# Layer 1's edge pass of a two-layer graph network: one-hots of odd chunks on ScalarE, the key inside its tile, the key column by one transfer

## The chip, the cores and the metric

The kernel runs on one core of a Trainium2 chip. The time is the device time of one execution in microseconds: before the change the median of three runs is 828.88 us (828.81 to 829.34). The five engines are called PE (matmul; PEld is its weight load), DVE (VectorE), ACT (ScalarE), POOL (GpSimd) and SP (SyncE, which here only starts transfers).

## The reference, cut to what matters

Two graph layers run one after the other on 625 nodes of 512 values and 10,000 edges. Each begins with a layer norm and a maximum with zero. Layer 0 is an attention layer over the edges with a feed-forward part. Layer 1, where the change lies, computes this (x is 625x512, C = F = 128, idx_i is the sorted destination, idx_j the source):

```
xs = x[:, :C] @ (W_in2f_s / np.sqrt(C))
xv = jnp.einsum('nci,cf->nfi', x[:, C:].reshape(n, C, 3), W_in2f_v) / np.sqrt(C)
sj = xs[idx_j]
vj = xv[idx_j]
u = r_ij / jnp.linalg.norm(r_ij, axis=-1, keepdims=True)
Yv = Y1_SCALE * u
o0a = sj * Y0
o0b = jnp.einsum('efi,ei->ef', vj, Yv) / np.sqrt(3.0)
s2 = jnp.stack([o0a, o0b], axis=-1).reshape(e, 2 * F)
v2 = jnp.stack([sj[:, :, None] * Yv[:, None, :], vj * Y0], axis=2)
h = shifted_softplus(f_ij @ Wf1 + bf1)
W = (h @ Wf2 + bf2) * rcut_ij[:, None]
m_s = s2 * W[:, :2 * F]
m_v = (v2.reshape(e, 2 * F, 3) * W[:, 2 * F:4 * F, None]).reshape(e, 6 * F)
agg = jax.ops.segment_sum(concatenate([m_s, m_v, ...]), idx_i, num_segments=n)
```

Small matrix products over `agg` follow. Of `agg` only the first 8 F columns are used, so each node collects eight rows of 128 values: one from `o0a`, three from `sj * Yv`, one from `o0b` and three from `vj * Y0`.

## The kernel before

**Tiles and chunks.** The nodes lie in 5 tiles of 128. The edges are sorted by destination tile into slots: the rows of a table in HBM, `slots_dram[1]`, with a head of 6 words (destination key, source index, three components of the unit vector, one unused) and 512 filter values, 518 words in all. 128 slots are a chunk, and all slots of a chunk have their destination in one tile. There are CH = 84 chunks.

**The edge pass** (about 606 to 762 us) goes over the 84 chunks once. For a chunk c:

- SP loads its 128 rows into one of 32 buffers, `w_buf(c)` (L530). From chunk 32 on it waits until the buffer's chunk is done.
- POOL copies the key column of the chunk into column c of `keys` (L641), and then starts the gather of the 128 source rows from `x_table` into one of 6 buffers (L644). From chunk 6 on the gather waits until chunk c-6 was last read, which `keep_vectors` (L1257) announces by `read_done`. Two gathers share a semaphore, so chunk c counts as landed when both gathers of its pair (c and c+1 for an even c) are.
- DVE multiplies filter and scalar part (L1268, announces `t_done`), adds the second and third term of the dot product (L1271, L1276), keeps two products of the chunk before for later (L1257), makes the one-hot matrix of the keys (L1248), and multiplies again (L1280). It waits for itself by semaphores: L1276 for L1271, and L1280 for L1276.
- ACT makes the first term of the dot product of the next chunk (`dot_first`, L827) and three products with the unit vector (L835), which wait for `t_done`. The buffer M of these products has three places, so `dot_first(c+3)` and L1268 of chunk c+3 wait until PE has finished chunk c.
- PE multiplies the one-hot with the products: a 512-column matmul (L1589) after `tu_done` (ACT's three) and `oh3_done` (the one-hot), a 256-column one (L1592) after L1280. Each is two matmul instructions in the trace, as the values are fp32. The sums stay in PSUM.

The one-hot before the change compares 0..127 plus the first row of the chunk's tile, `local[:, 1, c]`, with the key, so it takes two columns as scalars.

**The vector pass** (about 765 to 802 us) goes over the chunks again for the two kept products, with the one-hots made anew by DVE from `keys`, since the buffers of the chunks have been reused by then, and one 256-column product each on PE (L1602).

**Order.** Every engine's program is written out by hand, one block per engine, and the order in the block is the order of the engine. `link` makes an engine wait for its own last instruction. Loops are unrolled.

The change touches the head of the slots (`bucket`, in front of both layers), `filter_jobs` on ACT, the loads and gathers of SP and POOL, the loops of ACT, DVE and PE in the edge pass, and the one-hots of the vector pass.

## Time and profile before

| what | value |
|---|---|
| median of 3 runs | 828.88 us |
| the profiled execution's own time | 831.24 us |
| its span, first to last instruction | 829.5 us |
| mean granted PE clock | 0.973 |
| busy: PE, DVE, ACT, POOL | 689.9, 572.7, 310.1, 487.2 us |
| HBM read, written | 106.63 MB, 61.07 MB |

The profile is one execution, with every instruction's start and duration. It has a page with busy times, a chain of waits followed back from the end, and groups of instructions; the trace behind it can be asked for any stretch. A row of the timeline gives start, duration, engine, line, what is written and read with shapes, how often in a row, and in brackets the idle time of the engine just before with what ended it. Times are in us from the span's start. A duration is not the same as what an instruction costs its engine: two neighbours overlap where the second does not wait for the first, and the distance of their starts is then shorter than the duration.

### The profile page before, as it was taken

What the parts mean: (1) busy time and instruction counts of PE and PEld (TensorE: products, weight loads), DVE (VectorE), ACT (ScalarE), POOL (GpSimd) and SP (SyncE); (2) the same over time, 40 slices, a digit from 0 to 9 for tenths busy, and PEclk for the clock granted to TensorE, in tenths of its full rate; (3) what the DMA queues carried; (4) which work ended last, traced back from release to release, by engine and by line L of the source; (5) the groups of instructions that cost most, each with busy time, mean ns of one, the idle gap of its engine ahead of it and who ended that gap; (6) DMA issues with size and microseconds to landing.
All of it is one profiled execution on the core that took longest, in us unless ns stands there. A gap on an engine that the chain in (4) does not pass through costs nothing.

```text
span 829.5 us, 9956 instructions
## 1 busy us (share of the span) xinstructions
PE 689.9 (83%) x2807; PEld 399.0 (48%) x2807; DVE 572.7 (69%) x1549; ACT 310.1 (37%) x705; POOL 487.2 (59%) x564
## 2 busy tenths in 40 slices
PE   0199779499999969999896999999757777888996
PEld 0166444255555525555444776454324333433885
DVE  6932743587887578897679541534279999998864
ACT  0122754278778640000042112000046666775021
POOL 6777770777777537777645771632098998661000
PEclk9999999699999989999998999999889999999999
DMA  8300893456658979766688994825878888541001
GB/s 263 114 5 4 309 317 99 117 160 179 181 163 234 389 245 395 241 180 188 216 281 269 334 377 167 271 111 184 327 220 283 288 285 285 176 147 51 1 1 63
DMA packets 76535, 168.39 MB, mean 203 GB/s; under 512 B 15260, under 2 KB 18774, under 8 KB 75232
## 3 DMA queue, kind: packets, MB, share of 16 engines
q1 hardware_dynamic: 46736, 96.65, 34.6%
q0 software_dynamic: 26096, 69.23, 26.1%
q10 hardware_dynamic: 3650, 1.87, 0.8%
q8 instruction: 25, 0.41, 0.2%
q14 instruction: 28, 0.23, 0.1%
HBM read 106.63 MB, written 61.07 MB: 202 GB/s over the span
## 4 chain that ended last, share of the span: by engine, by line
PE 54%; DVE 17%; POOL 14%; ACT 6%; issue 5%; DMA 4%; ACTq 0%; DVEq 0%; SPq 0%; POOLq 0%
PE PS L1537 9%; PE PS L1559 8%; POOL ARENA L644 8%; PE PS L1501 7%; PE PS L1353 6%; PE PS L1384 4%; PE PS L1602 4%; PE PS L1409 2%; PE PS L1350 2%; POOL keys L641 2%; DMA s_table<-ARENA 2%; PE PS L1435 1%; PE PS L1432 1%; POOL ARENA L629 1%; DVE ARENA L1280 1%
## 5 line engine op out<-in xcount | busy, mean ns | idle before, releaser
L1589 PE MATMUL PS<-ARENA,O 128*128 128x512 f32 x168 | 92.8, 634 | 36.4 <-ACT ARENA L835 29.8
L608 POOL DMA_INDIRECT logit<-s_table,gidx x88 | 85.0, 965 | 44.8 <-issue 26.5
L1501 PE MATMUL PS<-ARENA,O 128*128 128x512 f32 x176 | 96.5, 641 | 2.7 <-DVE ARENA L1169 2.7
L596 POOL DMA_INDIRECT slots_dram<-BIG,pos x80 | 78.5, 981 | 28.6 <-issue 24.1
L1353 PE MATMUL PS<-wf,WO 128*125 128x512 f32 x160 | 83.5, 624 | 7.6 <-ACT WP L710 3.3
L1100 DVE TENSOR_REDUCE MAXIMA<-PS 128x8 f32<-128x1024 f32 x44 | 53.7, 1223 | 27.1 <-PE PS L1435 27.0
L1537 PE MATMUL PS<-BIG 128*128 128x320 f32 x256 | 70.9, 441 | 1.6 <-ACT BIG L792 1.6
L1559 PE MATMUL PS<-BIG,ARENA 128*128 128x512 f32 x160 | 70.3, 593 | 0.9 <-ACT ARENA L801 0.9
L644 POOL DMA_INDIRECT ARENA<-x_table,BIG x49 | 59.1, 1206 | 14.6 <-DVE BIG L1257 5.5
L1537 PEld LDWEIGHTS PS<-BIG 128*128 128x128 f32 x256 | 49.6, 194 | 22.8 <-ACT BIG L792 2.0
L629 POOL DMA_INDIRECT ARENA<-v_table,gidx x48 | 50.2, 1046 | 14.6 <-issue 11.9
L1589 PEld LDWEIGHTS PS<-ARENA,O 128*128 128x128 f32 x168 | 27.3, 192 | 61.5 <-issue 59.9
L1503 PEld LDWEIGHTS PS<-logit,O 128*128 128x128 f32 x176 | 33.8, 192 | 42.6 <-issue 42.6
L1592 PEld LDWEIGHTS PS<-ARENA,O 128*128 128x128 f32 x168 | 32.2, 192 | 40.9 <-issue 40.9
L1592 PE MATMUL PS<-ARENA,O 128*128 128x256 f32 x168 | 50.5, 383 | 0.0
L835 ACT ACTIVATE ARENA<-ARENA,BIG 128x128 f32<-128x128 f32 x147 | 47.8, 387 | 3.0 <-DVE ARENA L1268 2.7
L1559 PEld LDWEIGHTS PS<-BIG,ARENA 128*128 128x128 f32 x160 | 29.7, 190 | 35.3 <-issue 33.9
L789 ACT ACTIVATE BIG<-PS 128x512 f32<-128x512 f32 x5 | 2.9, 601 | 109.5 <-PE PS L1523 109.5
L1353 PEld LDWEIGHTS PS<-wf,WO 128*125 128x125 f32 x160 | 25.3, 189 | 26.1 <-issue 6.1
L1384 PE MATMUL PS<-BIG 128*128 128x320 f32 x128 | 36.8, 451 | 1.0 <-ACT BIG L680 1.0
L710 ACT ACTIVATE WP<-PS,rcut 125x512 f32<-125x512 f32 x41 | 28.4, 692 | 22.0 <-PE PS L1353 19.8
L1169 DVE TENSOR_TENSOR ARENA<-ARENA,logit 128x512 f32<-128x512 f32 x48 | 33.0, 687 | 3.7 <-DMA ARENA<-v_table,gidx 3.7
(337 smaller groups left out, 1538.8 us busy)
## 6 DMA issues: line engine op xcount, KB each, us to landing
BIG<-slots_dram SPq DMA_DIRECT2D x49, 259.0 KB, 4.6
w_table<-WP SPq DMA_DIRECT2D x41, 256.0 KB
w_table<-BIG SPq DMA_DIRECT2D x39, 256.0 KB
BIG<-in_L_gnn_W_dram SPq DMA_DIRECT2D x16, 256.0 KB, 4.5
ARENA<-w_table SPq DMA_DIRECT2D x16, 256.0 KB, 4.2
s_table<-ARENA SPq DMA_DIRECT2D x3, 1280.0 KB
WP<-w_table SPq DMA_DIRECT2D x15, 256.0 KB, 5.5
s_table<-ARENA SPq DMA_DIRECT2D x3, 1220.0 KB
```

The source lines that it names most:

```text
L596: pool.indirect_dma_start(out=slots_dram[0][:, :], out_offset=bass.IndirectOffsetOnAxis(ap=pos_all[:, 0, c:c + 1], axis=0), in_=packs[0][: ...
L608: pool.indirect_dma_start(out=logit[:, c, :], out_offset=None, in_=s_table[:, :], in_offset=bass.IndirectOffsetOnAxis(ap=gidx[:, 2, c:c + ...
L629: pool.indirect_dma_start(out=v_buf(c), out_offset=None, in_=v_table[:, :], in_offset=bass.IndirectOffsetOnAxis(ap=gidx[:, 0, c:c + 1], ax ...
L644: pool.indirect_dma_start(out=xg[:, c % XR, :, :].rearrange("p j f -> p (j f)"), out_offset=None, in_=x_table[:, :], in_offset=bass.Indire ...
L1100: dve.tensor_reduce(out=cmax[:, :, c], in_=pair(2 * (c % 2)).rearrange("p (h n) -> p h n", h=H), axis=X_AXIS, op=ALU.max).then_inc(S("max_ ...
L1353: ins = pe.matmul(bank[0:EP, :], hid[g % 2][:, j * EP:(j + 1) * EP], wf2[:, :], start=True, stop=True)
L1384: ins = pe.matmul(PS[:, QK_BANKS[n % 3] + a, 0:NH], wqkv[:, k, b * P:(b + 1) * P], ht[:, k, a * NH:(a + 1) * NH], start=(k == 0), stop=(k ...
L1501: pe.matmul(PS[:, ds(tile, 1), :].rearrange("p a n -> p (a n)"), O[:, m, :], msgs[:, m, :], start=False, stop=False)
L1537: ins = pe.matmul(PS[:, 4 + 2 * (f % 2) + a, 0:NH], w1[:, k, f * P:(f + 1) * P], ht[:, k, a * NH:(a + 1) * NH], start=(k == 0), stop=(k == ...
L1559: ins = pe.matmul(PS[:, t, :], gelu_t[:, f, t * P:(t + 1) * P], w2[:, f, :], start=(f == 0), stop=(f == FT - 1))
L1589: pe.matmul(scatter_bank(tile), O[:, c % 4, :], M[:, c % 3, 0:4, :].rearrange("p m f -> p (m f)"), start=False, stop=False)
L1592: pe.matmul(scatter_half(tile), O[:, c % 4, :], M[:, c % 3, 4:6, :].rearrange("p m f -> p (m f)"), start=False, stop=False).then_inc(S("ag ...
```

## The change

Five edits belong together.

1. The key stored in the head of a layer 1 slot becomes the destination within its tile (0 to 127) in place of the node number. Three DVE instructions in `bucket(1)` compute it, and the column of tile starts `local[:, 1, :]` with its one instruction goes.
2. The one-hot of DVE has one column as scalar in place of two.
3. In the edge pass the one-hots of odd chunks are made by ACT in two operations: the absolute distance |key - n| (`key_distance`), then max(0, 1 - distance) (`one_hot`). They are made two chunks ahead: `key_distance(c + 2)` stands after `dot_first(c + 1)` of an odd c, `one_hot(c + 2)` behind the three products of chunk c. PE waits on `oh3_act` for odd chunks and on `oh3_done` for even ones.
4. POOL's 84 copies into `keys` go. SP loads the whole column in one transfer of 128 x 84 single words behind the last chunk's load, and SP's loads don't wait on the copies any more.
5. In `filter_jobs` a semaphore of its own is replaced by the counter of ACT's chain; order and waits there stay.

```diff
@@ SP
                     sp.wait_ge(S("agg1_mm"), c - WR + 1)
-                    sp.wait_ge(S("keyed"), c - WR + 1)
                 sp.dma_start(w_buf(c), slots_dram[1][c * P:(c + 1) * P, :]).then_inc(S(f"w_in{c % WR // 8}"), 16)
+            sp.dma_start(keys[:, :], slots_dram[1][0:CH * P, 0:1].rearrange("(c p) w -> p (c w)", p=P),
+                         allow_slow_non_contiguous=True).then_inc(S("keyed"), 16)
@@ POOL
                 pool.wait_ge(*w_landed(c))
-                pool.tensor_copy(out=keys[:, c:c + 1], in_=w_buf(c)[:, 0:1]).then_inc(S("keyed"), 1)
                 if c >= XR:
@@ ACT
+            def key_distance(c):
+
+                act.wait_ge(*w_landed(c))
+                return link.mark(act.activation(O[:, c % 4, :], iota_n[:, :], ACT.Abs, bias=w_buf(c)[:, 0:1], scale=-1.0))
+
+            def one_hot(c, distance):
+
+                act.wait_ge(link.sem, distance)
+                act.activation(O[:, c % 4, :], O[:, c % 4, :], ACT.Relu, bias=1.0, scale=-1.0).then_inc(S("oh3_act"), 1)
+
+            distance = key_distance(1)
             dot_first(0)
+            one_hot(1, distance)
             for c in range(CH):
                 if c + 1 < CH:
                     dot_first(c + 1)
+                if c % 2 and c + 2 < CH:
+                    distance = key_distance(c + 2)
                 act.wait_ge(S("t_done"), c + 1)
                 for i in range(3):
                     ins = act.activation(M[:, c % 3, 1 + i, :], M[:, c % 3, 6, :], ACT.Copy, scale=unit(c, i))
                 ins.then_inc(S("tu_done"), 1)
+                if c % 2 and c + 2 < CH:
+                    one_hot(c + 2, distance)
@@ DVE, bucket(k)
-                dve.tensor_copy(out=pack[k][:, :, 0], in_=keyf[:, k, :])
+                if k == 0:
+                    dve.tensor_copy(out=pack[k][:, :, 0], in_=keyf[:, k, :])
+                else:
+                    link(dve.tensor_scalar(cum[:, 1, :].bitcast(I32), keyi[:, k, :], 7, None, ALU.arith_shift_right))
+                    link(dve.tensor_copy(out=cum[:, 2, :], in_=cum[:, 1, :].bitcast(I32)))
+                    dve.scalar_tensor_tensor(out=pack[k][:, :, 0], in0=cum[:, 2, :], scalar=float(-TW[k]), in1=keyf[:, k, :],
+                                             op0=ALU.mult, op1=ALU.add)
@@ DVE, chunk_tiles(k)
-                    dve.tensor_scalar(local[:, 1, :], tilef[:, 1, :], float(P), None, ALU.mult)
@@ DVE, edge pass and vector pass
-                dve.tensor_scalar(O[:, c % 4, :], iota_n[:, :], local[:, 1, c:c + 1], key, ALU.add, ALU.is_equal).then_inc(S("oh3_done"), 1)
+                dve.tensor_scalar(O[:, c % 4, :], iota_n[:, :], key, None, ALU.is_equal).then_inc(S("oh3_done"), 1)
...
-                one_hot(c, w_buf(c)[:, 0:1])
+                if c % 2 == 0:
+                    one_hot(c, w_buf(c)[:, 0:1])
...
-            dve.wait_ge(S("keyed"), CH)
+            dve.wait_ge(S("keyed"), 16)
@@ PE
-                pe.wait_ge(S("oh3_done"), c + 1)
+                pe.wait_ge(S("oh3_act" if c % 2 else "oh3_done"), c // 2 + 1)
```

On ACT, in the edge pass, before (chunks 2 to 4; the names HN and WO are homes of chunk buffers, ARENA holds the products and the gathered rows):

```order
329 L827 ACTIVATE ARENA<-ARENA,HN 128x128 [waits agg1_mm,x_in1]
330 L835 ACTIVATE ARENA<-ARENA,WO 128x128 [waits t_done]
331 L835 ACTIVATE ARENA<-ARENA,WO 128x128 x2
332 L827 ACTIVATE ARENA<-ARENA,HN 128x128 [waits agg1_mm,x_in2]
333 L835 ACTIVATE ARENA<-ARENA,HN 128x128 [waits t_done]
334 L835 ACTIVATE ARENA<-ARENA,HN 128x128 x2
335 L827 ACTIVATE ARENA<-ARENA,HN 128x128 [waits agg1_mm,x_in2]
```

And now (L832 is `dot_first`, L837 `key_distance`, L842 `one_hot`, L854 the three products):

```order
334 L832 ACTIVATE ARENA<-ARENA,HN 128x128 [waits agg1_mm,x_in1]
335 L854 ACTIVATE ARENA<-ARENA,WO 128x128 [waits t_done]
336 L854 ACTIVATE ARENA<-ARENA,WO 128x128 x2
337 L832 ACTIVATE ARENA<-ARENA,HN 128x128 [waits agg1_mm,x_in2]
338 L837 ACTIVATE O<-iota_n,HN 128x128 [waits w_in0]
339 L854 ACTIVATE ARENA<-ARENA,HN 128x128 [waits t_done]
340 L854 ACTIVATE ARENA<-ARENA,HN 128x128 x2
341 L842 ACTIVATE O<-O 128x128 [waits act_chain]
342 L832 ACTIVATE ARENA<-ARENA,HN 128x128 [waits agg1_mm,x_in2]
```

In the turn of an odd chunk two instructions are new: one between `dot_first`, which waits for PE, and the three products, one behind them. The turn of an even chunk is as it was.

On DVE, in the edge pass, before (two chunks from L1271 of the first on):

```order
832 L1271 SCALAR_TENSOR_TENSOR ARENA<-ARENA,HN 128x128 [waits dot_a]
833 L1257 TENSOR_TENSOR BIG<-ARENA,WO 128x256 [waits m_done]
834 L1276 SCALAR_TENSOR_TENSOR ARENA<-ARENA,HN 128x128 [waits dot]
835 L1248 TENSOR_SCALAR O<-iota_n,local,HN 128x128
836 L1280 TENSOR_TENSOR ARENA<-HN,ARENA 128x256 [waits dot]
837 L1268 TENSOR_TENSOR ARENA<-HN,ARENA 128x2x128 [waits agg1_mm,x_in2]
838 L1271 SCALAR_TENSOR_TENSOR ARENA<-ARENA,HN 128x128 [waits dot_a]
839 L1257 TENSOR_TENSOR BIG<-ARENA,HN 128x256 [waits m_done]
840 L1276 SCALAR_TENSOR_TENSOR ARENA<-ARENA,HN 128x128 [waits dot]
841 L1248 TENSOR_SCALAR O<-iota_n,local,HN 128x128
```

And now (L1302 is the third term of the dot product, L1307 the product behind it):

```order
832 L1297 SCALAR_TENSOR_TENSOR ARENA<-ARENA,HN 128x128 [waits dot_a]
833 L1283 TENSOR_TENSOR BIG<-ARENA,WO 128x256 [waits m_done]
834 L1302 SCALAR_TENSOR_TENSOR ARENA<-ARENA,HN 128x128 [waits dot]
835 L1307 TENSOR_TENSOR ARENA<-HN,ARENA 128x256 [waits dot]
836 L1294 TENSOR_TENSOR ARENA<-HN,ARENA 128x2x128 [waits agg1_mm,x_in2]
837 L1297 SCALAR_TENSOR_TENSOR ARENA<-ARENA,HN 128x128 [waits dot_a]
838 L1283 TENSOR_TENSOR BIG<-ARENA,HN 128x256 [waits m_done]
839 L1302 SCALAR_TENSOR_TENSOR ARENA<-ARENA,HN 128x128 [waits dot]
840 L1274 TENSOR_SCALAR O<-iota_n,HN 128x128
841 L1307 TENSOR_TENSOR ARENA<-HN,ARENA 128x256 [waits dot]
```

For an odd chunk the instruction that stood between the third term and the product that waits for it is gone.

## Rows read from the trace of the kernel before

**Rows 1.** The chain of waits, 606 to 705 us, by engine and line:

```profile
by line: POOL ARENA L644 66.5%; POOL keys L641 17.4%; issue 9.1%; DMA ARENA<-x_table,BIG 5.7%; DVE ARENA L1268 0.8%; DVE ARENA L1271 0.6%; DVE ARENA L1280 0.4%; DVE MAXIMA L1257 0.3%; DVE ARENA L1276 0.3%; DVE O L1248 0.1%
```

**Rows 2.** Busy time in windows: stretch, us, busy by engine, clock, DMA share, GB/s:

```profile
620.00:705.00 85.00, 64.55 (x183) 32.33 (x182) 83.19 (x274) 56.53 (x184) 76.39 (x93) 1.00 0.89 284
```

**Rows 3.** Timeline of DVE, L1268 of chunks 0, 52 and 83:

```profile
605.90 0.43 DVE L1268 TENSOR_TENSOR ARENA<-WO,ARENA 128x256 f32<-128x256 f32 x1 [8.22 <-DMA ARENA<-x_table,WO]
...
702.60 0.43 DVE L1268 TENSOR_TENSOR ARENA<-BIG,ARENA 128x256 f32<-128x256 f32 x1 [0.74 <-DMA ARENA<-x_table,BIG]
...
758.38 0.43 DVE L1268 TENSOR_TENSOR ARENA<-BIG,ARENA 128x256 f32<-128x256 f32 x1
```

**Rows 4.** Timeline of POOL, a turn in the middle of the pass:

```profile
673.75 0.21 POOL L641 COPY keys<-H 128x1 f32<-128x1 f32 x1
674.12 1.44 POOL L644 DMA_INDIRECT ARENA<-x_table,H  x1 [0.16 <-issue]
```

**Rows 5.** Timeline of POOL, a gather late in the pass:

```profile
730.95 0.98 POOL L644 DMA_INDIRECT ARENA<-x_table,H  x1 [0.57 <-DVE WO L1257]
```

**Rows 6.** Timeline of DVE, a chunk late in the pass:

```profile
729.67 0.41 DVE L1268 TENSOR_TENSOR ARENA<-HN,ARENA 128x256 f32<-128x256 f32 x1
...
730.27 0.41 DVE L1257 TENSOR_TENSOR WO<-ARENA,WO 128x256 f32<-128x256 f32 x1
730.60 0.34 DVE L1276 SCALAR_TENSOR_TENSOR ARENA<-ARENA,HN 128x128 f32<-128x128 f32 x1
730.87 0.34 DVE L1248 TENSOR_SCALAR O<-iota_n,local,HN 128x128 f32<-128x128 f32 x1
731.13 0.41 DVE L1280 TENSOR_TENSOR ARENA<-HN,ARENA 128x256 f32<-128x256 f32 x1
```

**Rows 7.** Timeline of DVE, layer 0's one-hot, one scalar column:

```profile
401.10 0.28 DVE L1166 TENSOR_SCALAR O<-iota_n,local 128x128 f32<-128x128 f32 x1
401.30 0.68 DVE L1169 TENSOR_TENSOR ARENA<-HN,logit 128x512 f32<-128x512 f32 x1
```

**Rows 8.** Timeline of DVE, an instruction that waits for the one before:

```profile
821.12 0.29 DVE L1316 SCALAR_TENSOR_TENSOR X<-PS,X 128x128 f32<-128x128 f32 x1 [1.25 <-PE PS L1632]
821.44 0.69 DVE L1319 SCALAR_TENSOR_TENSOR X<-PS,X 128x384 f32<-128x384 f32 x1
```

**Rows 9.** Timeline of PE, one chunk late in the pass:

```profile
729.66 1.12 PE L1589 MATMUL PS<-ARENA,O 128*128 128x512 f32 x2 [0.24 <-DVE O L1248]
730.62 0.60 PE L1592 MATMUL PS<-ARENA,O 128*128 128x256 f32 x2
```

**Rows 10.** Timeline of ACT, one turn at the same place:

```profile
730.12 0.99 ACT L835 ACTIVATE ARENA<-ARENA,HN 128x128 f32<-128x128 f32 x3 [0.19 <-DVE ARENA L1268]
731.32 0.40 ACT L827 ACTIVATE ARENA<-ARENA,HN 128x128 f32<-128x128 f32 x1 [0.21 <-PE PS L1592]
```

**Rows 11.** Timeline of ACT, without waits inside the turn:

```profile
642.89 0.97 ACT L835 ACTIVATE ARENA<-ARENA,BIG 128x128 f32<-128x128 f32 x3
643.76 0.39 ACT L827 ACTIVATE ARENA<-ARENA,BIG 128x128 f32<-128x128 f32 x1
```

**Rows 12.** The chain of waits, 606 to 705 us, its longest piece:

```profile
696.96 5.62 DMA ARENA<-x_table,BIG
```

**Rows 13.** DMA queues: packets, MB, share of 16 engines' span:

```profile
q1 hardware_dynamic: 46736, 96.65, 34.6%
...
q10 hardware_dynamic: 3650, 1.87, 0.8%
```

**Rows 14.** Timeline of SP's queue, its last load of the pass:

```profile
705.64 0.32 SPq L530 DMA_DIRECT2D BIG<-slots_dram  x1
```

**Rows 15.** Timeline of DVE, behind `bucket` and `chunk_tiles`:

```profile
83.33 2.46 DVE L1022 COPY ARENA<-PS 128x640 f32<-128x640 f32 x2 [14.17 <-PE PS L1397]
```

**Rows 16.** Busy time in a window: the vector pass:

```profile
765.00:802.00 37.00, 36.56 (x170) 31.78 (x169) 29.37 (x84) 0.35 (x1) 0.00 (x0) 1.00 0.00 1
```

**Rows 17.** Timeline of DVE at the start of the vector pass:

```profile
764.10 1.11 DVE L1248 TENSOR_SCALAR O<-iota_n,local,keys 128x128 f32<-128x128 f32 x4
```

More of the change, by code:

```diff
@@ L216, in gnn_two_layer_kernel @@
         rcut = sb("rcut", [EP, EC])
-        local = sb("local", [P, 2, CH0])
+        local = sb("local", [P, CH0])
         local_w = sb("local_w", [P, CH0])
@@ L313, in __call__, with mark @@
                 self.eng.wait_ge(self.sem, self.n)
+            def mark(self, ins):
+                self.n += 1
+                ins.then_inc(self.sem, 1)
+                return self.n
         class LoopChain:
@@ L700, in filter_jobs @@
                             act.wait_ge(S("h_sb"), g)
-                        act.activation(za, bank[:, 0:4 * EP], ACT.Abs, bias=bf1[:, :]).then_inc(S("z_abs"), 1)
+                        abs_done = link.mark(act.activation(za, bank[:, 0:4 * EP], ACT.Abs, bias=bf1[:, :]))
                         act.activation(zr, bank[:, 0:4 * EP], ACT.Relu, bias=bf1[:, :]).then_inc(S("job_sb"), 1)
-                        act.wait_ge(S("z_abs"), g + 1)
+                        act.wait_ge(link.sem, abs_done)
                         act.activation(za, za, ACT.Exp, scale=-1.0).then_inc(S("z_exp"), 1)
@@ L1049, in _ @@
                                           in1=slots0[:, :, 0], op0=ALU.mult, op1=ALU.add))
-            link(dve.scalar_tensor_tensor(out=local[:, 0, :], in0=tile_p[:, :], scalar=float(-P), in1=slots0[:, :, 0],
+            link(dve.scalar_tensor_tensor(out=local[:, :], in0=tile_p[:, :], scalar=float(-P), in1=slots0[:, :, 0],
                                           op0=ALU.mult, op1=ALU.add))
@@ L1165, in _ @@
                     dve.wait_ge(S("agg_mm"), c + 3 - MR)
-                dve.tensor_scalar(O[:, m, :], iota_n[:, :], local[:, 0, c:c + 1], None, ALU.is_equal
+                dve.tensor_scalar(O[:, m, :], iota_n[:, :], local[:, c:c + 1], None, ALU.is_equal
                                   )
@@ L1600, in _ @@
                 tile = turn_tiles[c % 4]
-                pe.wait_ge(S("oh3_done"), CH + c + 1)
+                pe.wait_ge(S("oh3_done"), CH // 2 + c + 1)
                 pe.matmul(scatter_half(tile), O[:, c % 4, :], vector_kept(c).rearrange("p i f -> p (i f)"),
```

## The prediction, made before the changed kernel was run

> **What bounds the kernel now.** I began with the chain of waits, cut to the edge pass, since a share of busy time over the whole kernel says nothing of this stage. From 606 to 705 us two thirds of the chain is POOL's gather and 17.4% its copy into `keys`, with 9.1% of issue between them [rows 1]: POOL leads, not DVE. The windows then show DVE just as full: 83.19 of 85 us, POOL 76.39, and the DMA engines at 0.89 [rows 2]. The starts of L1268 give the pace. Chunks 0 to 52 take 702.60 - 605.90 = 96.70 us, 1.860 a chunk; the 31 chunks from 52 to 83 take 55.78 us, 1.799 a chunk [rows 3]. The pass is 152.48 us from the first start to the last.
>
> The timelines tell the two parts apart. In the first, POOL's turn is 1.44 of gather, 0.21 of copy and 0.16 of issue [rows 4]: it never rests, and at times the gathered rows come late, so that DVE idles 0.74 us at chunk 52 [rows 3]. In the second, POOL waits 0.57 us for DVE in every turn [rows 5] and DVE runs without a gap [rows 6]. So two limits have to go, and the change touches both.
>
> **POOL's copies.** 84 copies go. POOL's turn falls from 1.81 to 1.44 + 0.16 = 1.60 us, under any pace that I find below. Ahead of the first pair's landing stand two copies of about 0.2: the pass starts some 0.4 us earlier.
>
> What is late next is the gather itself. POOL can start the gather of chunk c+6 once L1257 of chunk c has ended: 730.27 + 0.41 = 730.68, and the gather starts at 730.95, 0.27 later [rows 5, 6]. The worst pair counts, that of chunks c and c+1: the odd gather hangs on L1257 that runs in the turn of chunk c-4, and ends 1.01 us after its L1268 (730.68 - 729.67). The longest wait for a landing is 5.62 us from the gather's start [rows 12]. Needed is 1.01 + 0.27 + 5.62 = 6.90 us within four turns, so a pace of 1.725 or more hides even that one. I therefore let nearly all stalls of the first part go.
>
> **DVE.** The one-hot costs its engine 731.13 - 730.87 = 0.26 us, not its 0.34 [rows 6]. Two effects:
>
> - Even chunks: one scalar column in place of two. Layer 0's one-hot is that form; its successor starts 0.20 after it [rows 7]. That saves 0.06.
> - Odd chunks: no one-hot, but it covered L1276, on which L1280 waits. Such a pair starts its second 0.32 after a first of 0.29, so 0.03 is the price of the wait [rows 8]. L1280 then comes 0.34 + 0.03 = 0.37 after L1276 where it came 0.53 after it [rows 6]. That saves 0.16, not 0.26.
>
> On average DVE's turn becomes 1.80 - 0.11 = 1.69 us.
>
> A rule bears on the second point. "VectorE: DVE Perf Modes" in the Trainium skill (The DRAIN you can't avoid) says that the next operation waits for the pipe to empty with or without a semaphore, so that the semaphore costs nothing. By that the whole 0.26 would be saved and the turn would be 1.64. The starts here disagree: an unheld successor comes 0.08 before the end of the one before [rows 6], a held one 0.03 behind it [rows 8].
>
> **ACT, and the loop that it closes with PE.** ACT gets 84 operations more, two per odd chunk. Operations of this size start 0.29 apart when nothing holds them (0.87 for three) [rows 11]. A pair of chunks then takes 10 x 0.29 = 2.9 us of ACT against 3.4 to 3.6 us of time, so ACT is not full. The bounds of one such operation are 0.29 (overlapped) and 0.40 (alone) [rows 10, 11]; the new ones are of the same size with other functions, and I take 0.29.
>
> But the place of `key_distance` matters. Follow PE's work on an odd chunk c:
>
> - PE's start to the start of `dot_first(c+3)`, which waits for it: 731.32 - 729.66 = 1.66 [rows 9, 10].
> - `dot_first` 0.29, then `key_distance` 0.29: new.
> - the three products of chunk c+2 until their end: 0.99 [rows 10].
> - to PE's start on them: 0.25 (PE's other release, by the one-hot, takes 730.87 + 0.34 = 731.21 to the next turn's start at 729.66 + 1.80 = 731.46) [rows 6, 9].
>
> The sum is 3.48 us for two chunks, 1.74 a chunk. Before, 0.60 stood between the start of `dot_first` and the products (729.52, from 731.32 less a turn, to 730.12 [rows 10]), and half of it was a wait for DVE: the new operation fills just this rest, and once DVE is faster it is what holds. On even chunks the loop is 3.19. So the odd loop, at 1.74, sets the pace before DVE at 1.69 does. With 0.40 for the new operation it is 1.795, no gain in the second part. `one_hot` behind the products lies in no such loop.
>
> **The key column.** 10,752 single words: 672 for each of 16 DMA engines, if shared evenly. SP's last load is issued at 705.64 [rows 14], after the change about 6 us earlier; the column is needed where the vector pass begins, 764.10 now [rows 17], about 756.8 then. That is a cover of some 57 us, and DVE would wait for the rest. No row shows a transfer of single words. The nearest is ACT's queue with 512-byte packets: 0.8% of 16 x 829.5 us over 3650 packets is 29 ns each. The 2 KB packets of SP's queue take 98 ns [rows 13]. The bounds are nothing and 672 x 98 ns = 66 us; by the row that is nearest in size it is 19 us, hidden. While it runs the gathers share engines with it, in a part where they have over 1 us to spare; I put 0.
>
> "DMA: Bandwidth & Descriptors" in the Trainium skill (Rules for kernel authors) advises against this form, since a strided last dimension becomes one descriptor per element. It changes neither end of the range: I have counted one per word already.
>
> **The rest.** In `bucket(1)` and `chunk_tiles` DVE gets three small instructions for two, about 0.4 us, in front of a wait of 14.17 us for PE [rows 15]: nothing, or 0.4 us without that cover. In the vector pass PE is busy 36.56 of 37 us [rows 16], so a shorter one-hot gives nothing there. `filter_jobs` keeps its order.
>
> **The sum.** First part: 52 x 1.76 (1.74 and 0.02 for landings that are late all the same) = 91.5, where it was 96.7: 5.2 us. Second part: 31 x 1.74 = 53.9, where it was 55.8: 1.9 us. Start: 0.4 us. Together 7.5 us, from the profiled 831.24 us to 823.7. The medians lie 2.36 us lower, so 828.88 - 7.5 = **821.4 us**. Its own range is 820.4 to 823.5 (late landings from 0 to 0.06 us a chunk in the first part).
>
> **Rivals.**
>
> - *DVE sets the pace.* If PE's and ACT's waits overlap more than I count, 83 turns at 1.69 are 140.3 us: 12.2 and 0.4 gained, 816.3 us. For it: DVE's rows are exact and have no gap. Against it: the loop is read at a place where each of its steps really waits for the one before.
> - *The DMA engines are the limit.* They are busy at 0.89 in the first part [rows 2]. If they can't give more than their 284 GB/s, the 1.860 stays there and only the start and the second part remain: 2.3 us, 826.6 us. Against it: 1.860 x 0.89 / 1.76 is 0.94, still below one, and only the gathers are urgent, since 32 chunks are loaded ahead.
> - *The key column lands late: slower.* At 98 ns a word it is issued at 699.6 and lands 66 us and a latency of about 2 later, at 767.6, 10.8 us after it is needed: 821.4 + 10.8 = 832.2 us. It decides from 57 / 672 = 85 ns a word on. For it: each word is a read of its own at a distance of 2072 bytes. Against it: small packets cost a third of that here.
> - *Nothing is gained.* The two new operations cost ACT 0.4 each or more and the gathers stay as late as they are: 828.9 us.
>
> **Chances.** The forecast with its loop 0.50; DVE's pace 0.16; DMA limit 0.18; no change 0.06; the column late, or ACT much worse, 0.10. A measurement of this kernel can tell about 0.2%, 1.7 us, from no change. Faster: 0.50 + 0.16 + 0.18 and a little of the unchanged case, 0.85; same 0.06; slower 0.09. The range from 816.0 to 827.5 leaves out the last two cases and little else.
>
> **What would show it.** L1280's successor (now L1307) should start 0.37 us after L1302 on odd chunks and 0.46 on even ones. The chain of waits from 606 to 700 us should have lost POOL's gather as its main part, and POOL should wait for DVE in most turns. In the second part the first of three products on an odd chunk should start right behind `key_distance`, with no wait for DVE, and a pair of chunks should take 3.48 us. The key column should land before 757 us. The forecast is wrong if the pair takes 3.38 us (DVE's pace) or if DVE waits for `x_table`'s landings as often as before; it fails altogether if DVE waits for `keyed`, or if the pair grows over 3.6 us.

## The result, and the profile after

The changed kernel takes 825.53 us (median of 20 runs, 823.06 to 829.18), the kernel before 829.90 us (20 runs on the same chip, 827.18 to 835.03): a ratio of 0.9949 with a 95% interval of [0.9934, 0.9964]. It is faster, by 0.51%, which is 4.2 us. The forecast was 7.5 us. The profiled execution took 825.53 us with a span of 823.8 us, against 831.24 and 829.5.

| stretch of the profiled execution | before | after | gained | forecast |
|---|---|---|---|---|
| start of chunk 0's first product on DVE | 605.90 | 604.76 | 1.14 | 0.4 |
| chunks 0 to 52 | 96.70 us | 92.97 us | 3.73 | 5.2 |
| chunks 52 to 83 | 55.78 us | 54.74 us | 1.04 | 1.9 |
| chunk 83 to DVE's first copy of the sums | 5.12 us | 5.67 us | -0.55 | 0 |
| from there to the end of the span | 66.00 us | 65.66 us | 0.34 | 0 |

The gains add up to 5.70 us, the whole difference of the spans. Some 0.6 us of the start came from work ahead of the pass (the last statistics end at 590.82 instead of 591.43). Rows [3] of before are answered on DVE's timeline by these (L1294 is the old L1268; start, duration, engine, line, tiles, and in brackets the idle time before and its end), with the rows of the four stalls for a landing that are longest:

```profile
604.76 0.43 DVE L1294 TENSOR_TENSOR ARENA<-WO,ARENA 128x256 f32<-128x256 f32 x1 [7.99 <-DMA ARENA<-x_table,WO]
...
627.10 0.42 DVE L1294 TENSOR_TENSOR ARENA<-BIG,ARENA 128x256 f32<-128x256 f32 x1 [1.38 <-DMA ARENA<-x_table,BIG]
...
662.41 0.42 DVE L1294 TENSOR_TENSOR ARENA<-WO,ARENA 128x256 f32<-128x256 f32 x1 [1.29 <-DMA ARENA<-x_table,WO]
...
670.29 0.42 DVE L1294 TENSOR_TENSOR ARENA<-HN,ARENA 128x256 f32<-128x256 f32 x1 [0.71 <-DMA ARENA<-x_table,HN]
...
697.73 0.42 DVE L1294 TENSOR_TENSOR ARENA<-BIG,ARENA 128x256 f32<-128x256 f32 x1
...
709.68 0.43 DVE L1294 TENSOR_TENSOR ARENA<-BIG,ARENA 128x256 f32<-128x256 f32 x1 [1.34 <-DMA ARENA<-x_table,BIG]
...
752.47 0.42 DVE L1294 TENSOR_TENSOR ARENA<-BIG,ARENA 128x256 f32<-128x256 f32 x1
```

Between stalls the pass runs at 1.65 and 1.73 us a chunk, 1.69 on average. 52 x 1.69 = 87.9, so 5.1 us of the first part lie above the steady pace; 31 x 1.69 = 52.4, so 2.3 us of the second do. Of these DVE stands idle for landings 3.4 and 1.5 us, and 0.48 us for PE at chunk 4. The rest is turns that are longer though DVE doesn't wait for a landing in them, such as those of 1.83 us behind a late pair. These 5.1 and 2.3 us are called stalls below. The steady pace is better than forecast (1.74); the stalls are what was to go.

The chain of waits from 606 to 700 us shows the same. It is to be held against [rows 1]. Four of its longest pieces (start, us, what):

```profile
620.80 6.28 DMA ARENA<-x_table,BIG
...
657.73 4.66 DMA ARENA<-x_table,WO
664.28 5.98 DMA ARENA<-x_table,HN
...
678.92 5.15 DMA ARENA<-x_table,BIG
```

Landings of gathers have 29.1% of that chain (17.7, 6.4 and 5.0), where they had 5.7%, POOL's gather still has 30.3% where it had 66.5%, and issue has 29.8% where it had 9.1%. Issue is on POOL's timeline late in the pass, the place of [rows 5]:

```profile
738.98 1.20 POOL L649 DMA_INDIRECT ARENA<-x_table,BIG  x1 [0.52 <-issue]
740.71 1.13 POOL L649 DMA_INDIRECT ARENA<-x_table,BIG  x1 [0.53 <-issue]
```

and on DVE's at the same place, the turn of an odd chunk, then that of an even one [rows 6]:

```profile
738.94 0.41 DVE L1294 TENSOR_TENSOR ARENA<-BIG,ARENA 128x256 f32<-128x256 f32 x1
...
739.54 0.42 DVE L1283 TENSOR_TENSOR H<-ARENA,H 128x256 f32<-128x256 f32 x1
739.88 0.34 DVE L1302 SCALAR_TENSOR_TENSOR ARENA<-ARENA,BIG 128x128 f32<-128x128 f32 x1
740.25 0.43 DVE L1307 TENSOR_TENSOR ARENA<-BIG,ARENA 128x256 f32<-128x256 f32 x1
740.60 0.42 DVE L1294 TENSOR_TENSOR ARENA<-BIG,ARENA 128x256 f32<-128x256 f32 x1
...
741.53 0.34 DVE L1302 SCALAR_TENSOR_TENSOR ARENA<-ARENA,BIG 128x128 f32<-128x128 f32 x1
741.79 0.28 DVE L1274 TENSOR_SCALAR O<-iota_n,BIG 128x128 f32<-128x128 f32 x1
741.99 0.41 DVE L1307 TENSOR_TENSOR ARENA<-BIG,ARENA 128x256 f32<-128x256 f32 x1
```

`keep_vectors` (L1283) ends at 739.54 + 0.42 = 739.96, and the gather that it lets go starts at 740.71, 0.75 us later. Before, that distance was 0.27 at this place [rows 5, 6]; in the first part it was 0.50 to 1.45 us, which the section on the prediction comes back to. In the changed kernel's trace the wait for `read_done` (L648) is an instruction of POOL's own, and the gather carries the wait for the loaded rows. Before, the copy carried the latter, and the gather the former.

The new transfer, in the view of the tile `keys` (times of its issue, and us to its landing):

```profile
L535 SPq DMA_DIRECT2D keys<-slots_dram x1: 428/428/428, 701.4 to 701.4; - x1
...
DMA to landing us min/median/max: 13.6/13.6/13.6
```

It needed 13.6 us, not 19, and nothing waited for it. But inside its 702 to 715 us lies the gather of chunk 59, from 703.18 to 709.66, for which DVE stalled 1.34 us. The DMA queues in three stretches: 703 to 710 us, then the landing of the gathers issued in 702 to 714 us, then 716 to 740 us (queue: packets, MB, share of 16 engines; issues: line, us to landing):

```profile
q1 hardware_dynamic: 8060, 0.29, 78.1%
q0 software_dynamic: 238, 0.79, 47.6%
...
ARENA<-x_table,BIG POOLq DMA_INDIRECT x5, 6.5
...
q0 software_dynamic: 1099, 3.61, 48.0%
...
ARENA<-x_table,BIG POOLq DMA_INDIRECT x5, 3.5
```

A gather packet takes 0.476 x 16 x 7 us / 238 = 224 ns beside the words and 0.480 x 16 x 24 us / 1099 = 168 ns behind them, and a gather lands in 6.5 us instead of 3.5. The queue of SP counts 57504 packets where it had 46736 [rows 13]: 10,768 more, the 10,752 words and little else.

### The profile page after: what moved, and what is told of

Same layout as the page of the kernel before. It is cut to its first block, busy times and chain, and to the rows that moved or that the text cites. A ratio compares the mean times of both kernels' runs of the same rounds, so it can differ in the third digit from the quotient of the medians.

```text
span 823.8 us, 9988 instructions
## 1 busy us (share of the span) xinstructions
PE 688.9 (84%) x2801; PEld 397.6 (48%) x2807; DVE 558.5 (68%) x1508; ACT 326.2 (40%) x789; POOL 454.0 (55%) x480
## 3 DMA queue, kind: packets, MB, share of 16 engines
q1 hardware_dynamic: 57504, 96.69, 34.9%
## 4 chain that ended last, share of the span: by engine, by line
PE 57%; DVE 12%; ACT 9%; DMA 8%; issue 7%; POOL 7%; ACTq 0%; DVEq 0%; POOLq 0%; SPq 0%
PE PS L1564 9%; PE PS L1586 8%; PE PS L1528 7%; PE PS L1380 6%; PE PS L1629 4%; PE PS L1411 4%; POOL ARENA L649 4%; DMA ARENA<-x_table,BIG 3%; PE PS L1436 2%; PE PS L1616 2%; PE PS L1377 2%; PE PS L1462 1%; PE PS L1459 1%; ACT ARENA L854 1%; DMA ARENA<-x_table,WO 1%
## 5 line engine op out<-in xcount | busy, mean ns | idle before, releaser
L649 POOL DMA_INDIRECT ARENA<-x_table,BIG x49 | 54.5, 1112 | 30.5 <-issue 25.4
L854 ACT ACTIVATE ARENA<-ARENA,BIG 128x128 f32<-128x128 f32 x147 | 47.5, 386 | 0.0
L806 ACT ACTIVATE ARENA<-PS,cols 128x640 f32<-128x640 f32 x16 | 12.7, 794 | 58.9 <-PE PS L1564 58.9
```

The lines of the kernel that those rows point to most:

```text
L649: pool.indirect_dma_start(out=xg[:, c % XR, :, :].rearrange("p j f -> p (j f)"), out_offset=None, in_=x_table[:, :], in_offset=bass.Indire ...
L854: ins = act.activation(M[:, c % 3, 1 + i, :], M[:, c % 3, 6, :], ACT.Copy, scale=unit(c, i))
```

## Experiments

Each was timed in 5 rounds; ratios are to the kernel before within the same job (the four jobs had 830.40, 829.72, 830.04 and 832.10 us for it). First the changed kernel again:

> The changed kernel again, as the measure for the other kernels of this job. Its profile had 147.7 us from the first to the last chunk start of the edge pass (82 of 83 steps at 1.65 or 1.73 where nothing is late, 7.4 us of stalls for gathered rows on top), and its median was 4.4 us under the kernel before. Expected: 4 to 5.5 us under before, ratio 0.993 to 0.995.

Measured: 0.9953 [0.9933, 0.9973], 826.32 us. In its profile the pass takes 149.21 us where the first one had 147.71. So one profile's pass is good to about 1.5 us. The stalls keep their places more than their sizes: the longest are at chunks 14, 32, 58 and 60, where the first profile had 12, 32, 36 and 58.

### What POOL waits with, and the column's place in the queue

```diff
-                pool.wait_ge(*w_landed(c))
                 if c >= XR:
                     pool.wait_ge(S("read_done"), c - XR + 1)
+                pool.wait_ge(*w_landed(c))
```

> The changed kernel with POOL's two waits ahead of a gather in the other order: first for the freed buffer, then for the landed chunk. Theory A (the form of the wait): in the changed kernel the gather itself carries the wait for the landed chunk, long over, and the wait for the freed buffer is an instruction of its own ahead of it, so the gather starts 0.72 us after the release; with the order turned the gather carries the wait that matters and starts 0.27 us after it, as in the kernel before. The gathers come 0.45 us earlier, most of the 5.1 us of stalls in the first part go: 2 to 4 us under the changed kernel. Theory B (the DMA engines are the limit): the landing is later by as much as the gather is earlier, no gain over 0.5 us. Theory C (POOL's own gap of 0.5 us behind each gather is a cost of issuing): the distance from release to gather stays at 0.72.

Measured: 0.9939 [0.9913, 0.9964], pass 146.83 us. The direction is the expected one, but not beyond the intervals. In its trace every second gather late in the pass starts 0.27 us behind DVE's release, and those between as soon as POOL is free, 0.53 us behind it.

```diff
+            sp.dma_start(keys[:, :], slots_dram[1][0:CH * P, 0:1].rearrange("(c p) w -> p (c w)", p=P),
+                         allow_slow_non_contiguous=True).then_inc(S("keyed"), 16)
             for c in range(CH):
...
-            sp.dma_start(keys[:, :], ...
```

> The changed kernel with the key column's transfer issued ahead of the chunk loads, at about 572 us, in place of behind them. Theory A (the column's 10,752 words delay the gathers beside them, 702 to 714 us): the stalls of 1.35 and 0.2 us at chunks 58 and 60 go, 1.5 us under the changed kernel, if the loads behind it are in time. Rival: those stalls were chance like the ones at chunks 12 and 32, and appear elsewhere: no gain. Second rival: the column holds up the chunk loads behind it by 10 us or more and the first gathers wait: slower.

Measured: 0.9973 [0.9953, 0.9994]; both edits together:

> Both edits: POOL's waits turned, and the key column ahead of the chunk loads. If both theories A hold the gains add up: 3.5 to 5.5 us under the changed kernel, the pass near 83 x 1.69 = 140.3 us from first to last chunk start. If the DMA engines are the limit: under 1 us.

Measured: 0.9968 [0.9951, 0.9985]. Ahead of the loads the column costs its landing at the pass's start: chunk 0 begins at 607.82 and 609.25 in place of 604.76. The second part then takes 53.23 and 53.04 us instead of 54.74, as the 1.3 us stall at chunk 58 is gone. Both totals miss the gain that was expected. It's no better place, but it shows that the stall belongs to the column. The other profiles agree: all nine with the whole column behind the last load stall at chunk 58 or 60 or both, and none of the other eight does.

### One part of the change alone, or undone

Edit 4 alone, on the kernel before:

```diff
                 pool.wait_ge(*w_landed(c))
-                pool.tensor_copy(out=keys[:, c:c + 1], in_=w_buf(c)[:, 0:1]).then_inc(S("keyed"), 1)
...
+            sp.dma_start(keys[:, :], slots_dram[1][0:CH * P, 0:1].rearrange("(c p) w -> p (c w)", p=P), ...
```

> The kernel before with one part of the change alone: POOL's copies go and the key column comes by one transfer; DVE still makes all one-hots with two scalar columns. Theory A (the separate wait and the column's transfer eat the gain): DVE's step is 1.80 in the steady state as before, the gathers start 0.72 us after their release, stalls of 1 us and more stay at a few chunks; the pass is 150 to 152 us against 152.5, the total 0 to 2 us under before. My prediction's theory (the copies were a bound of POOL that goes): all 3.2 us of the first part above 52 x 1.80 go, and 0.4 at the start.

Measured: 1.0043 [1.0028, 1.0058], slower. By itself this edit is a loss of 3.1 us (832.85 against 829.72). In its profile the first part takes 95.80 us, where it took 96.70; the loss is in the second part, 59.39 us in place of 55.78, with a stall of 2.01 us at chunk 58. The same kernel with POOL's two waits turned:

> The kernel of e3 (the one before with its copies replaced by the one transfer; 3.1 us slower than before, pass 155.2 us) with POOL's two waits in the other order, so that the gather carries the wait for its buffer. If the form of the wait costs e3 its loss: the gathers start 0.3 to 0.5 us after the release, the pass is 152 to 153 us, the total within 1.2 us of before. If the column's transfer does it alone: the stall of 2 us at chunk 58 stays and the total is still 2 us or more slower than before.

Measured: 0.9999 [0.9979, 1.0019]. The order of two waits is worth 0.44% here, and the intervals don't touch, though the two ran in different jobs. The profiles show 1.6 us of it in the pass: its parts now take 94.93 and 58.62 us. What is left of the loss is again in the second part, beside the column. POOL's timeline, of edit 4 alone (first two rows), and turned (last two):

```profile
738.73 1.48 POOL L644 DMA_INDIRECT ARENA<-x_table,BIG  x1 [0.30 <-issue]
740.52 1.48 POOL L644 DMA_INDIRECT ARENA<-x_table,BIG  x1 [0.30 <-issue]
```
```profile
739.58 0.94 POOL L644 DMA_INDIRECT ARENA<-x_table,BIG  x1 [0.85 <-DVE H L1257]
741.38 0.94 POOL L644 DMA_INDIRECT ARENA<-x_table,BIG  x1 [0.85 <-DVE H L1257]
```

In the upper pair a gather shows 1.48 us of busy time, 0.54 more than the lower pair's 0.94, in the same turn of 1.79. What stretches there is no work of the gather.

The change without edit 4 (copies kept):

> The changed kernel with the copies of POOL kept and no key transfer: the key within its tile and ACT's one-hots alone. If POOL's copies bound the pass, POOL's turn stays at 1.79 to 1.81 in the first part and the pass gains only in the second: 31 x 0.11 = 3.4 us at most, first part 95 to 97 us. If the copies cost POOL nothing, since they lie in the gap that a gather leaves behind it, the first part gains as well (92 to 94 us) and the total is as fast as the changed kernel or faster, as no words disturb the gathers.

Measured: 0.9925 [0.9903, 0.9946], 823.47 us, against 0.9949 and 0.9953 for the whole change; the intervals overlap a little. The first part takes 93.75 us, as with the whole change (92.97 and 93.85), and the second 53.16 us (54.74 and 55.36). So with or without copies the first part is the same, and the difference lies where the column is. POOL's timeline shows how short its turn can be when it catches up:

```profile
670.54 1.70 POOL L649 DMA_INDIRECT ARENA<-x_table,H  x1 [1.23 <-DVE ARENA L1283]
672.25 0.19 POOL L646 COPY keys<-H 128x1 f32<-128x1 f32 x1
672.60 0.99 POOL L649 DMA_INDIRECT ARENA<-x_table,H  x1 [0.15 <-issue]
673.59 0.19 POOL L646 COPY keys<-BIG 128x1 f32<-128x1 f32 x1
673.94 0.97 POOL L649 DMA_INDIRECT ARENA<-x_table,BIG  x1 [0.15 <-issue]
```

A turn with a copy is 673.94 - 672.60 = 1.34 us. Without copies the shortest of the changed kernel is 605.05 - 603.80 = 1.25:

```profile
603.80 0.94 POOL L649 DMA_INDIRECT ARENA<-x_table,HN  x1 [0.30 <-issue]
605.05 0.96 POOL L649 DMA_INDIRECT ARENA<-x_table,HN  x1 [0.30 <-issue]
```

So in the shortest turns a copy costs 0.09 us, not 0.21: behind a gather POOL leaves 0.30 us anyway, and most of the copy lies in it.

Next the kernel with copies kept, and with the column transferred all the same, into a tile that nobody reads:

```diff
+        unread = sb("unread", [P, CH])
...
+            sp.dma_start(unread[:, :], slots_dram[1][0:CH * P, 0:1].rearrange("(c p) w -> p (c w)", p=P), ...
```

> The kernel of e4 (copies kept, in-tile key, ACT's one-hots; 823.5 us, second part 53.2 us) with the transfer of the key column issued as well, at its place behind the last chunk load, into a tile that nothing reads. It prices the transfer by itself. Theory A (its words delay the gathers beside them): stalls at about chunk 58, the second part 1 to 2.5 us longer than in e4, the total 1 to 2.5 us over e4. Rival (the loss of the changed kernel against e4 is all the form of the wait): no difference to e4.

Measured: 0.9960 [0.9945, 0.9976], 0.35% behind the kernel without it (0.9925 [0.9903, 0.9946], in another job; the intervals just meet). In the second part DVE stalls 0.88 and 1.83 us at chunks 58 and 60, and this part takes 56.34 us in place of 53.16. The words alone cost about 3 us, unread, a little more than the 1 to 2.5 us expected.

DVE makes all one-hots (edit 3 undone):

```diff
-                if c % 2 == 0:
-                    one_hot(c, w_buf(c)[:, 0:1])
+                one_hot(c, w_buf(c)[:, 0:1])
```

> The changed kernel with DVE making all one-hots again, in the new form with one scalar column; ACT as before. DVE's step should be 1.80 - 0.06 = 1.74 on every chunk, the pass 0.05 x 83 = 4.1 us longer than the changed kernel's where DVE sets the pace, less where a late gather does: 1.5 to 4 us. If the first part is bound by gathers alone, it does not change there (93 us) and only the second part grows by 1.5 us.

Measured: 0.9988 [0.9973, 1.0003]. ACT's one-hots are worth 0.35 to 0.39% (about 3 us), which is most of what the change brings. The first part grows as well, to 95.45 us, so it is not bound by gathers alone.

`key_distance` out of the loop between ACT and PE:

```diff
-                if c % 2 and c + 2 < CH:
-                    distance = key_distance(c + 2)
                 act.wait_ge(S("t_done"), c + 1)
...
-                    one_hot(c + 2, distance)
+                    one_hot(c + 2, key_distance(c + 2))
```

> The changed kernel with key_distance moved behind the three products of its turn, in front of one_hot. Theory A (the loop of ACT and PE through key_distance binds, as I predicted with 1.74 a chunk, though it came out near 1.69): the loop gets shorter by 0.29 per pair, PE starts an odd chunk earlier, and the pass's end comes 0.6 us sooner behind the last chunk start; the step falls below 1.69 only if DVE is not the limit. Theory B (DVE's own 3.38 per pair sets the pace): the step stays 1.65 and 1.73, the total within 1 us of the changed kernel.

Measured: 0.9975 [0.9954, 0.9995], no faster; the loop got 0.3 us shorter, the pace late in the pass stayed at 1.65 and 1.73. So DVE is right behind it, as the section on the prediction shows.

### The column in pieces

The turned waits, and seven transfers of 12 columns each, paced by chunks done:

```diff
+            for a in range(0, CH, 12):
+                sp.wait_ge(S("agg1_mm"), 54 + a * 24 // CH)
+                sp.dma_start(keys[:, a:a + 12], ...).then_inc(S("keyed"), 16)
```

> The changed kernel with POOL's waits turned as in e1 and the key column in 7 transfers of 12 chunks each, paced by finished chunks 54 to 74, so that some 1500 words at a time meet the gathers. If the column's words cost by standing in a gather's way for 10 us on end: the stalls at chunks 58 and 60 go, second part 52.5 to 53.5 us where e1 has 54.9, the total 1 to 2 us under e1. If the cost is per word, however spread: as e1.

Measured: 0.9909 [0.9891, 0.9927], 821.62 us, pass 144.97 us. Each piece lands in 3.1 to 4.0 us, the stalls at chunks 58 and 60 are gone, and the second part takes 53.24 us, within the 52.5 to 53.5 expected. Against the turned waits alone (0.9939, in another job) that is 0.3% better, with intervals that overlap.

### One semaphore for each gather's landing

Here chunk c waits for its own gather, not for both of its pair:

```diff
-            return S(f"x_in{c % XR // 2}"), 32 * (c // XR + 1)
+            n = c % XR
+            base = 16 * len([i for i in range(CH0) if i % VR // 2 == n]) if n > 2 else 0
+            return S(f"v_in{n}" if n > 2 else f"x_in{n}"), base + 16 * (c // XR + 1)
```

On the change with copies kept:

> The kernel of e4 with one semaphore for each of the six gather buffers in place of one for two, so that a chunk waits for its own gather alone. If what is left of the first part's stalls (93.8 us where 52 steps of 1.69 would be 87.9) is the late odd gather of a pair: an even chunk's need is met one step earlier, the stalls shrink by half or more, 2 to 4 us under e4. If the DMA engines are the limit there, the stalls move to the odd chunks: within 1 us of e4.

Measured: 0.9872 [0.9852, 0.9893], 819.36 us, 0.53% under the kernel with shared semaphores. DVE waits for no landing behind the first one; the first part takes 90.15 us, the pass 142.88. On the kernel before:

> The kernel before with nothing changed but the semaphores of the gathers, one for each of the six buffers in place of one for two. My prediction read POOL's turn of 1.81 us as a bound of the first part. If it is, nothing is gained here: 96 to 97 us for the first part. If the first part was bound by the landing of a pair's odd gather, and POOL's turn was only stretched to DVE's step, the first part falls to near 52 x 1.80 = 93.6 us, 2 to 3.5 us under before in total.

Measured: 0.9938 [0.9917, 0.9959]. This kernel has none of the change, POOL's copies included, and its first part takes 694.11 - 600.51 = 93.60 us, just 52 turns of 1.80:

```profile
600.51 0.43 DVE L1270 TENSOR_TENSOR ARENA<-WO,ARENA 128x256 f32<-128x256 f32 x1 [6.64 <-DMA ARENA<-x_table,WO]
...
694.11 0.43 DVE L1270 TENSOR_TENSOR ARENA<-BIG,ARENA 128x256 f32<-128x256 f32 x1
```

DVE waits for no landing behind the first one. Yet the kernel's chain of waits from 606 to 700 us names POOL for nearly everything:

```profile
by line: POOL ARENA L646 61.0%; POOL keys L643 29.9%; issue 9.3%
```

On the whole change:

> The changed kernel with one semaphore for each gather buffer. If late landings of pairs are the whole of what my prediction missed, the separate wait and the key column cost nothing any more: the pass is 142 to 144 us as in e13 (142.9), the total 0.985 to 0.989 of before. If the column's words still delay gathers beyond a step of slack, the second part stays over 54 us and the total at 0.990 or more.

Measured: 0.9853 [0.9825, 0.9882], 818.47 us, first part 89.49 us, pass 143.79. The total is in the expected range, but the column still costs something: DVE stalls 0.36 and 1.01 us at chunks 58 and 60, and the second part takes 54.29 us. All three edits of this study on the change (turned waits, pieces, own semaphores):

> The changed kernel with POOL's waits turned, the key column in seven pieces, and one semaphore for each gather buffer: all three remedies, no copies on POOL. DVE's pace is then all that is left, 140 to 142 us for the pass; 0.984 to 0.988 of before, as e13 or up to 2 us under it. If the copies on POOL were harmless, as e4 says, it is no faster than e13.

Measured: 0.9823 [0.9795, 0.9852], 816.27 us, pass 141.42 us: the fastest of all, ahead of both kernels. The expected "no faster than e13" (own semaphores, copies kept), if the copies were harmless, did not come: it is 0.5% under that kernel (0.9872), in another job and with intervals that just meet. Of the 1.5 us between the two passes 0.9 lie in the first five turns. So a small price of the copies isn't excluded. DVE waits for one landing only, the first. What it waited for from 600 to 760 us in this kernel (us in total, times, longest):

```profile
DVE ARENA L1298 <- DMA ARENA<-x_table,WO: 6.6, 1, 6.6
DVE ARENA L1315 <- PE PS L1500: 2.9, 1, 2.9
DVE ARENA L1298 <- PE PS L1623: 0.7, 1, 0.7
```

and its chain of waits from 606 to 700 us:

```profile
by line: PE PS L1620 35.4%; ACT ARENA L858 25.4%; PE PS L1623 13.7%; ACT ARENA L836 11.5%; ACT O L841 8.4%; issue 5.8%; ACTq L835 0.5%
```

POOL and the landings are gone from the chain, and the loop of ACT and PE is left (L1620 and L1623 PE's matmuls, L858 the products, L836 `dot_first`, L841 `key_distance`). Behind its 0.7 us wait for PE at the start DVE has no gap there either, with turns of 1.66 and 1.73 us.

## The prediction, point by point

**What bounded the first part: the step that failed.** The prediction read 66.5% of POOL's gather and 17.4% of its copy in the chain, and POOL's 1.44 + 0.21 + 0.16 = 1.81 us, as a limit of POOL's own, which the removed copies would lift [rows 1, 4]. The kernel before with its own semaphores settles that it was none: same POOL, same copies, same kind of chain, and 3.1 us less (96.70 to 93.60). POOL even starts its gathers later there. Near the middle of its pass:

```profile
660.73 0.43 DVE L1259 TENSOR_TENSOR ARENA<-ARENA,WO 128x256 f32<-128x256 f32 x1
...
662.55 1.25 POOL L646 DMA_INDIRECT ARENA<-x_table,HN  x1 [0.16 <-issue]
...
664.33 1.24 POOL L646 DMA_INDIRECT ARENA<-x_table,H  x1 [0.16 <-issue]
```

DVE releases the gather at 661.16, and it starts 1.39 us later; earlier in that pass the distance is 1.99 us. POOL waits for nobody, and still its turn stays at 1.78 to 1.79 and it does not catch up, though it can turn in 1.34. So the 1.44 and 0.21 are not what its work costs, but what holds it at DVE's pace no run shows. It does no harm as long as an even chunk needn't wait for the odd gather of its pair; that wait, over the 1.80 that DVE needed, cost the 3.1 us. Removing the copies gave nothing in the first part that is clear of the scatter of a profile: over it the gathers start on average 0.93 us behind their release before, and 0.91 us in the changed kernel. Only with the waits turned as well does this fall, to 0.43 us in edit 4 alone, whose first part took 94.93 us. The same semaphores also let chunk 0 start after a wait of 6.64 us, where it was 8.22 [rows 3].

**"I therefore let nearly all stalls of the first part go".** The prediction's sum for the worst pair was 1.01 + 0.27 + 5.62 = 6.90 us within four turns. The form was right, two of its terms were not. The sum already fails on the kernel before: four turns of 1.80 are 7.20 us, so 6.90 leaves no stall, but DVE idled 0.74 us at chunk 52 [rows 3]. The landing of 5.62 us is the one it waited for [rows 12], and these rows stand around it:

```profile
695.15 0.42 DVE L1257 TENSOR_TENSOR ARENA<-ARENA,BIG 128x256 f32<-128x256 f32 x1
...
696.96 1.25 POOL L644 DMA_INDIRECT ARENA<-x_table,BIG  x1 [0.16 <-issue]
```

The gather was released at 695.57 and started 1.39 us later, not 0.27; the 0.27 was read late in the pass [rows 5, 6]. In the changed kernel, at the stall at 627.10, the turn of chunk 8 began at 618.88, `keep_vectors` of it ended at 619.90, the gather started at 620.80 and landed 6.28 us later. That is 1.02 + 0.90 + 6.28 + 0.02 = 8.22 us within 4 x 1.69 = 6.76: 1.46 us late, and DVE stood idle for 1.38. The copy's going did not bring the 0.27, as the gather's order of waits changed with it: 0.75 to 0.91 us in most turns, and 1.84 to 2.44 at chunks 33 to 36. The landing of 5.62 was one execution's longest piece; the first part had 6.28 here. And a faster DVE shortens the four turns themselves by 0.44 us. The first part was to come to 91.5 us and took 92.97: the stalls of 5.1 us are partly made up by the better steady pace.

**DVE's turn: right.** L1307 starts 0.37 us behind L1302 on odd chunks (739.88 to 740.25), 0.46 on even ones (741.53 to 741.99), as forecast, and the mean turn is 1.69, not 1.64.

**The loop of ACT and PE: right mechanism, one term too large.** The products start right behind `key_distance`, with no wait for DVE. ACT's timeline in the changed kernel:

```profile
747.09 0.40 ACT L832 ACTIVATE ARENA<-ARENA,BIG 128x128 f32<-128x128 f32 x1 [0.42 <-PE PS L1619]
747.39 0.39 ACT L837 ACTIVATE O<-iota_n,BIG 128x128 f32<-128x128 f32 x1
747.69 0.97 ACT L854 ACTIVATE ARENA<-ARENA,BIG 128x128 f32<-128x128 f32 x3
```

and PE's:

```profile
745.44 1.12 PE L1616 MATMUL PS<-ARENA,O 128*128 128x512 f32 x2 [0.44 <-ACT ARENA L854]
...
748.80 1.12 PE L1616 MATMUL PS<-ARENA,O 128*128 128x512 f32 x2 [0.45 <-ACT ARENA L854]
```

From PE's start to `dot_first` 1.65, two operations 0.60, the products 0.97, and to PE's start 748.80 - 748.66 = 0.14: 3.36 us. The forecast was 3.48, and nearly all of the excess is the last term: 0.25, taken from DVE's release of PE, where ACT's release takes 0.14. So the loop (3.36) and DVE (3.39, from 738.94 to 742.33) are level, and taking 0.3 us out of the loop alone gained nothing. Without stalls the second part would have taken 52.4 us, better than the 53.9 forecast. So both signs that the prediction named for its being wrong came: the pair takes 3.38 us, and DVE waits for landings more than before, 4.9 us in all where it was 1.7.

**The key column: hidden, but not free.** Its landing was put at 19 us and took 13.6; nobody waited for it. "I put 0" for what it does to its neighbours was wrong: beside it gathers are late by 1.3 us at chunk 58, and unread it costs 0.35%. The cover that the prediction counted on, "over 1 us to spare", was there: behind the words 1.02 + 0.75 + 3.5 = 5.3 us stand in four turns of 6.76. The later gather start took 0.48 us more of it than before, and the longer landing 3. "DMA: Bandwidth & Descriptors" in the Trainium skill (Rules for kernel authors) advises to rearrange such a transfer, since its strided last dimension becomes a descriptor for each element; the 10,768 more packets of the queue agree. The prediction dismissed the advice as changing nothing, and the price measured here is 0.35%.

**The start and the end.** The start gained 1.14 us, some 0.6 of it ahead of the pass, the rest near the 0.4 forecast. The end lost 0.55: at chunk 83 PE starts 2.45 us behind DVE where it was 1.80, and DVE waits 3.48 us for it where it waited 2.77. That was not in the sum.

**The rivals.** The DMA engines are not the limit: the fastest kernel runs the same gathers of the first part in 88.88 us in place of 92.97, at a busy share of 0.90 and 302 GB/s, above the 284 that the rival took for the most. The rival's number, 826.6 us, was near by luck. DVE's pace alone is what the last kernel reached, once the landings were out of the way: a pass of 141.42 us, for 140.3. That its total (816.27) is the rival's 816.3 is luck too: its job had 832.10 us for the kernel before, not 828.88, and the early start of chunk 0 is in it; the column landing late, and no gain at all, did not happen.

**Open.** Why some gathers start late without a cause in the traces: in the changed kernel one wait of POOL, ahead of the gather of chunk 33, ended at 657.52 although DVE had released it at 655.28. It isn't chance. The gather of chunk 33 starts 2.44 us behind its release in all seven profiles with this order of waits and no copies, and 1.30 us in the eight others that have the waits turned or the copies kept beside ACT's one-hots; ten of the fifteen stall at chunk 32 by 0.26 us or more. What holds POOL in DVE's pace without a wait is open as well, and with it what share of the late starts its copies have. That DVE's own work delays POOL's while both are busy would fit, but no run here tests it. Turning the waits on the whole change (0.14%) and sending the column in pieces (0.3%) point the expected way, but each lies within its intervals; only on edit 4 alone is the turning shown.

## What to carry over

A chain of waits that names one engine for nearly all of a pass says that the engine was last each time, not that it is slow: its shortest turn, where it catches up, is a lower bound of its cost, and only a run that takes away something else tells whether it was the limit. A sum of terms is to be tried on the kernel before: if it gives no stall where the rows show one, a term is wrong, and each term is to be read at the place that it is used for. Before an instruction is taken away, look which waits it carried, since they move to its neighbour and may set in later. Where a chunk waits for a pair's landing, price the later one: a semaphore for each gave 0.62% here by itself.

## What the runs showed of the hardware

- An indirect gather on POOL that had two waits in front of it carried the first in itself; the second was an instruction of its own. Released by the separate one, it started 0.75 us after the release, by the carried one 0.27.
- Behind a gather POOL stays 0.30 us without work; with a copy of 0.19 us in there the shortest turn was 1.34 us in place of 1.25. Beside a busy DVE its turn stayed at 1.79 us for tens of turns, without a wait that the profile shows and 1.39 to 1.99 us behind its releases.
- 10,752 single words, 672 for each of 16 DMA engines, landed in 13.6 us, and raised gather packets beside them from 168 to 224 ns; the gathers landed in 6.5 us instead of 3.5.
- PE started 0.14 us after the end of the ACT operation that released it; after DVE's it was 0.25.
